# One graph layer and one expert layer on one core: order of the last count products, the second norm and the first expert products

### What does this kernel compute?

```python
def reference(x, src, dst, W, b_w, a, b_a, rw, rb, w1, b1, w2, b2):
    # 625 tokens of 512, 10000 edges
    h = layernorm(x) @ W + b_w
    w = exp(leaky_relu((h @ a[:512])[dst] + (h @ a[512:])[src] + b_a, 0.2))
    alpha = w / segment_sum(w, dst)[dst]
    x = x + segment_sum(alpha[:, None] * h[src], dst)
    n = layernorm(x)
    # router: a tree of 7 sigmoids gives the probabilities of 8 leaves
    leaf = ones((625, 1))
    for d in range(3):
        off, m = 2 ** d - 1, 2 ** d
        p = sigmoid(n @ rw[off:off + m].T + rb[off:off + m])
        leaf = (leaf[:, :, None] * stack([1 - p, p], axis=2)).reshape(625, 2 * m)
    g = gelu(einsum('nd,edh->neh', n, w1) + b1, approximate=False)   # 8 experts, 512 to 2048
    y = einsum('neh,ehd->ned', g, w2) + b2
    return x + einsum('ned,ne->nd', y, leaf)
```

### What does the change do?

The last two count steps are interleaved: blocks 2 to 4 of step 18, then blocks 0 and 1 of steps 18 and 19, then blocks 2 to 4 of step 19. One one-hot row of step 19 goes from ScalarE to VectorE, and ScalarE's exponentials, copies and first high part change places. The router's high and low weights (7 columns each) are packed into one 128-column weight, so that a product takes two matmuls of three; a [15 x 8] selection matrix adds the two halves and the bias in place of the 7-column transpose, and the exponential comes behind it. Transposes move between other products, the last one into a y_ps bank; two `classic` outputs go to y_ps banks. VectorE takes block 3's norm ahead of block 1's low part, and block 4's normalize ahead of block 3's low part. The loads of w1 pair 3 and w2 pair 2 are issued ahead of the broadcast of b2.

```diff
-ACT_ROWS = (1, 1, 2, 2, 2, 1, 1, 0, 0) + (1,) + (2,) * 10
+ACT_ROWS = (1, 1, 2, 2, 2, 1, 1, 0, 0) + (1,) + (2,) * 9 + (1,)
...
+TRANSPOSED = [r_ps[:, bank, :] for bank in (0, 1, 2, 0, 1, 1, 0, 2, 1)] + [y_ps[:, 3, :]]
+CLASSIC_OUT = [r_ps[:, 0, :], r_ps[:, 1, :], r_ps[:, 2, :], y_ps[:, 4, :], y_ps[:, 3, :]] + [r_ps[:, b, :] for b in range(3)]
... SyncE
             load_w1(0, 2)
+            sp.wait_ge(front_ready, FRONT_PIECES)
+            load_w1(0, 3)
+            load_w2(0, 2)
             sp.wait_ge(s_lo_ready, 4)
             (broadcast of b2)
-            sp.wait_ge(front_ready, FRONT_PIECES)
-            load_w1(0, 3)
-            load_w2(0, 2)
... ScalarE
             far(18)
+            act.wait_ge(scores_ready, 1)
+            exponentials(0)
             far(19)
-            act.wait_ge(scores_ready, 1)
-            for jb in range(3):
-                exponentials(jb)
+            exponentials(1)
+            exponentials(2)
             take_counts(2, 0)
             exponentials(3)
             take_counts(2, 1)
             exponentials(4)
-            for jb in (2, 3, 4):
-                take_counts(2, jb)
-            for jb in range(NB):
+            take_counts(2, 2)
+            attention_hi(0)
+            take_counts(2, 3)
+            take_counts(2, 4)
+            for jb in range(1, NB):
                 attention_hi(jb)
...
-            transposed_hi(NB + 3, NB + 4)
+            transposed_hi(NB + 3)
+            take_logits(0)
+            transposed_hi(NB + 4)
             transposed_raw(NB + 3, NB + 4)
+            take_logits(1)
+            (Exp of the tree's y_ps into e_neg)
... VectorE
             transposed_lo(NB, from_raw=True)
-            transposed_lo(NB + 1, from_raw=True)
             denominators(3, 4)
             second_layernorm(3)
+            transposed_lo(NB + 1, from_raw=True)
             transposed_lo(NB + 2)
             denominators(4, 5)
             second_layernorm(4)
-            transposed_lo(NB + 3)
             (xn of block 4)
+            transposed_lo(NB + 3)
             transposed_lo(NB + 4)
... TensorE
-            for i in range(15, 19):
+            for i in range(15, 18):
                 count_steps(i, gr=2)
-            count_steps(19, gr=2, last=True)
+            for part, blocks in (((18,), (2, 3, 4)), ((18, 19), (0, 1)), ((19,), (2, 3, 4))):
+                (waits for the one-hot tiles of part[-1])
+                for jb in blocks:
+                    for i in part:
+                        for c in range(STEP):
+                            m = count_chunk(i, c, jb, stop=i == 19 and c == STEP - 1)
...
-                if jb == 4:
-                    transpose_block(NB + 2)
                 m = attend(4, jb, (0, 1))
             m.then_inc(agg_done, 1)
+            transpose_block(NB + 2)
... router
-                    m = product(y_ps[:, hf, 0:nw], (rwt_hi[:, k, :], rwt_lo[:, k, :]),
-                                (xt_hi[:, k, cols], xt_lo[:, k, cols]), k == 0, k == DK - 1)
+                    pe.matmul(y_ps[:, hf, 0:nw], rwt_both[:, k, :], xt_hi[:, k, cols], start=k == 0, stop=False)
+                    m = pe.matmul(y_ps[:, hf, 0:nw], rwt_both[:, k, :], xt_lo[:, k, cols], start=False, stop=k == DK - 1)
... tree
-                    m = pe.transpose(y_ps[0:TB, 2, 8 * b:8 * b + 7], e_neg_t[:, b * TB:(b + 1) * TB], ident[0:7, 0:7])
+                    m = pe.matmul(y_ps[0:TB, 2, 8 * b:8 * b + 8], logits[:, b * TB:(b + 1) * TB], select[:],
+                                  start=True, stop=True)
... order of the first products
-            classic(0, 0, (0,))
-            transpose_block(NB + 3)
+            classic(0, 0, (0,), between=lambda: transpose_block(NB + 3))
             pe.wait_ge(rt_ready, 1)
             router(0)
-            pe.wait_ge(xt_raw_ready, 3)
             transpose_block(NB + 4)
+            classic(0, 1, (0,))
             pe.wait_ge(xt_ready, NB + 5)
-            pe.wait_ge(xt_raw_ready, NB)
             router(1)
-            classic(0, 0, (1,))
-            tree()
-            classic(0, 1)
+            classic(0, 0, (1,), between=tree)
+            classic(0, 1, (1,))
```

More of the change, by code:

```diff
@@ L93, in gnn_ffn_kernel @@
         leaf = sb(ctx, "leaf", [TB, NB, E])
-        rb_col = sb(ctx, "rb_col", [7, 1])
-        rb_neg = sb(ctx, "rb_neg", [7, 1])
+        logits = sb(ctx, "logits", [15, N])
+        select = sb(ctx, "select", [15, 8])
+        e_neg = sb(ctx, "e_neg", [TB, NB, 8])
         one_plus = sb(ctx, "one_plus", [TB, NB, 7])
@@ L119, in gnn_ffn_kernel @@
             bw_bc = xn[:, 4, :]
-            rwt = sb(gnn, "rwt", [P, DK, P])
-            rwt_hi = sb(gnn, "rwt_hi", [P, DK, P], F32R)
-            rwt_lo = sb(gnn, "rwt_lo", [P, DK, P], F32R)
+            rwt = sb(gnn, "rwt", [P, DK, 7])
+            rwt_both = sb(gnn, "rwt_both", [P, DK, P], F32R)
             ba_bc = sb(gnn, "ba_bc", [TB, 1])
@@ L170, in gnn_ffn_kernel @@
         z_b = sb(ctx, "z_b", [P, NT])
-        e_neg_t = z_b[0:7, 0:N]
         g = sb(ctx, "g", [P, 2, NT])
@@ L192, in gnn_ffn_kernel @@
         xn_ready = sem("xn_ready")
+        xn_last_ready = sem("xn_last_ready")
         tp_done = sem("tp_done")
@@ L210, in gnn_ffn_kernel @@
         hg_lo_ready = sem("hg_lo_ready")
-        rb_ready = sem("rb_ready")
+        logits_ready = sem("logits_ready")
         tree_done = sem("tree_done")
-        tree_read = sem("tree_read")
         cnt_done = sem("cnt_done")
@@ L225, in gnn_ffn_kernel @@
         sum_column_ready = sem("sum_column_ready")
+        select_ready = sem("select_ready")
         rt_hi_ready = sem("rt_hi_ready")
@@ L301, in _ @@
             load_w2(0, 1)
-            sp.wait_ge(consts_ready, CONSTS)
-            sp.dma_start(rwt[:, :, 0:7], rw_t.rearrange("p (k n) -> p k n", k=DK)).then_inc(ffn_vec_in, 16)
-            sp.dma_start(rb_col[:], rb.rearrange("(p n) -> p n", n=1)).then_inc(ffn_vec_in, 16)
+            sp.wait_ge(select_ready, 3)
+            sp.dma_start(rwt[:], rw_t.rearrange("p (k n) -> p k n", k=DK)).then_inc(ffn_vec_in, 16)
+            sp.dma_start(select[14:15, 0:7], rb.rearrange("(p n) -> p n", p=1)).then_inc(ffn_vec_in, 16)
             sp.dma_start(b1_sb[:], b1_t).then_inc(ffn_vec_in, 16)
@@ L351, in _ @@
             pool.memset(xt_raw[:, :, N:NT], 0.0).then_inc(consts_ready, 1)
-            pool.memset(rwt[:], 0.0).then_inc(consts_ready, 1)
+            pool.memset(rwt_both[:].bitcast(F32), 0.0).then_inc(consts_ready, 1)
             pool.memset(s_bc[:, N:NP], 0.0).then_inc(consts_ready, 1)
             pool.wait_ge(consts_ready, CONSTS)
+            pool.memset(logits[:], 1.0).then_inc(select_ready, 1)
+            pool.memset(select[:], 0.0).then_inc(select_ready, 1)
+            pool.wait_ge(select_ready, 2)
+            pool.tensor_tensor(select[0:14, 0:7], ident[0:14, 0:7], ident[0:14, 7:14], ALU.add).then_inc(select_ready, 1)
             pool.wait_ge(ve_ready, 1)
@@ L380, in transposed_hi @@
                     act.activation(xt_hi[:, :, b * TB:(b + 1) * TB],
-                                   r_ps[:, TP_BANK[i], 0:DK * TB].rearrange("p (k n) -> p k n", k=DK),
+                                   TRANSPOSED[i][:, 0:DK * TB].rearrange("p (k n) -> p k n", k=DK),
                                    ACT.Copy).then_inc(xt_hi_ready, 1)
@@ L469, in _ @@
             act.wait_ge(ffn_vec_in, 48)
-            act.activation(rwt_hi[:], rwt[:], ACT.Copy).then_inc(rt_hi_ready, 1)
+            act.wait_ge(consts_ready, CONSTS)
+            act.activation(rwt_both[:, :, 0:7], rwt[:], ACT.Copy).then_inc(rt_hi_ready, 1)
             act.wait_ge(sbc_done, 1)
@@ L489, in _, with take_logits @@
             exponentials(4)
-            for jb in (2, 3, 4):
-                take_counts(2, jb)
-            for jb in range(NB):
+            take_counts(2, 2)
[3 more added lines that the diff above has]
+            for jb in range(1, NB):
                 attention_hi(jb)
+            def take_logits(hf):
+                act.wait_ge(router_done, hf + 1)
+                n0, w = HALVES[hf][0], min(HALVES[hf][1], N - HALVES[hf][0])
+                act.activation(logits[0:14, n0:n0 + w], y_ps[0:14, hf, 0:w], ACT.Copy).then_inc(logits_ready, 1)
             def second_normalize(b):
@@ L508, in _ @@
             transposed_raw(NB + 2)
-            transposed_hi(NB + 3, NB + 4)
+            transposed_hi(NB + 3)
+            act.wait_ge(select_ready, 3)
+            take_logits(0)
+            transposed_hi(NB + 4)
             transposed_raw(NB + 3, NB + 4)
[L512 to L517, removed]
+            take_logits(1)
+            act.wait_ge(tree_done, 1)
+            act.activation(e_neg[:], y_ps[0:TB, 2, 0:8 * NB].rearrange("p (b n) -> p b n", b=NB), ACT.Exp,
+                           scale=-1.0).then_inc(e_neg_ready, 1)
             def hidden_hi(e, q, part):
@@ L538, in tile_b @@
                     act.wait_ge(classic_done, 4 * q + 4)
```

(71 more changed lines are left out.)

### What did one profiled run look like?

How to read it: one execution, slowest core, us unless ns; L and a number is a source line. 1 busy time by engine, 2 the same in 40 slices (tenths; PEclk the granted TensorE clock), 3 DMA queues, 4 the chain that set the end, 5 groups by cost and what they waited for, 6 DMA issues and landing times.

```text
span 956.9 us, 15023 instructions
## 1 busy us (share of the span) xinstructions
PE 942.1 (98%) x5318; PEld 846.2 (88%) x5318; DVE 701.8 (73%) x1320; ACT 502.8 (53%) x842; POOL 7.1 (1%) x25
## 2 busy tenths in 40 slices
PE   9999799999999999999999999999999999999998
PEld 8899788888888888888888888888888888888886
DVE  8997657777676777777677867777777777786774
ACT  7774545545545545545545555545555545555542
POOL 1000100000000000000000000000000000000000
PEclk9999999999999999999999999999999999999999
DMA  6200073232222222223222222222222322223201
GB/s 167 58 1 1 23 158 105 88 89 67 76 79 88 88 88 67 74 79 88 88 88 67 75 77 88 88 88 66 77 76 88 88 88 69 75 76 88 88 23 54
DMA packets 54782, 74.06 MB, mean 77 GB/s; under 512 B 3212, under 2 KB 36108, under 8 KB 54629
## 3 DMA queue, kind: packets, MB, share of 16 engines
q1 hardware_dynamic: 54704, 73.65, 26.5%
q10 hardware_dynamic: 50, 0.05, 0.0%
HBM read 72.41 MB, written 1.28 MB: 77 GB/s over the span
## 4 chain that ended last, share of the span: by engine, by line
PE 92%; DVE 4%; DMA 2%; ACT 1%; issue 0%; SPq 0%; DVEq 0%
PE y_ps L1077 15%; PE y_ps L1078 15%; PE y_ps L1079 15%; PE r_ps L1077 14%; PE r_ps L1079 14%; PE r_ps L1078 14%; PE y_ps L1091 3%; DMA w_raw<-in_w 2%; PE y_ps L1176 1%; DVE oh_src L675 1%; PE r_ps L1176 1%; DVE oh_dst L679 1%; PE r_ps L1085 0%; DVE xt_lo L663 0%; DVE s_lo L926 0%
## 5 line engine op out<-in xcount | busy, mean ns | idle before, releaser
L1077 PE MATMUL y_ps<-w_hi,h_hi 128*125 128x512 f32 x640 | 252.0, 394 | 0.0
L1078 PE MATMUL y_ps<-w_lo,h_hi 128*125 128x512 f32 x640 | 251.8, 393 | 0.0
L1079 PE MATMUL y_ps<-w_hi,h_lo 128*125 128x512 f32 x640 | 251.4, 393 | 0.0
L932 DVE TENSOR_TENSOR h_lo<-g,h_hi 128x314 fp32r<-128x314 f32 (+1 forms) x192 | 114.0, 594 | 142.0 <-ACT h_hi L523 142.0
L1079 PEld LDWEIGHTS y_ps<-w_hi,h_lo 128*125 128x125 f32 x640 | 118.5, 185 | 29.9
L1077 PEld LDWEIGHTS y_ps<-w_hi,h_hi 128*125 128x125 f32 x640 | 118.8, 186 | 9.5
L1078 PEld LDWEIGHTS y_ps<-w_lo,h_hi 128*125 128x125 f32 x640 | 118.5, 185 | 9.3
L1077 PE MATMUL r_ps<-s_hi,wt_hi 128*128 128x314 f32 x372 | 114.5, 308 | 0.9 <-DVE u L1010 0.9
L1079 PE MATMUL r_ps<-s_hi,wt_lo 128*128 128x314 f32 x372 | 115.1, 309 | 0.0
L1078 PE MATMUL r_ps<-s_lo,wt_hi 128*128 128x314 f32 x372 | 114.0, 306 | 0.0
L619 ACT ACTIVATE g<-z,b_now 128x314 f32<-128x314 f32 x62 | 34.6, 558 | 146.0 <-DVE z L1032 146.0
(11 more groups left out here) (163 smaller groups left out, 1588.4 us busy)
## 6 DMA issues: line engine op xcount, KB each, us to landing
w_raw<-in_w SPq DMA_DIRECT2D x128, 512.0 KB, 3.6
b_all<-in_b SPq DMA_DIRECT2D x1, 1920.0 KB
acc<-in_x SPq DMA_DIRECT2D x1, 1200.0 KB
out_x<-acc SPq DMA_DIRECT2D x5, 240.0 KB
xt_raw<-in_w_gnn SPq DMA_DIRECT2D x1, 1024.0 KB, 11.7
xn<-in_a_vec SPq DMA_DIRECT2D x2, 240.0 KB
xn<-in_b_w SPq DMA_DIRECT2D x1, 240.0 KB
b_all<-in_b SPq DMA_DIRECT2D x1, 80.0 KB
```

The source lines that it names most:

```text
L932: dve.tensor_tensor(h_lo[q % 2][:, tile, cols], g[:, tile, cols], h_hi[q % 2][:, tile, cols].bitcast(F32), ALU.subtract).then_inc(h_ready, 1)
L1077: pe.matmul(out_ap, lhs[0], rhs[0], start=start, stop=False, skip_group_check=onto)
L1078: pe.matmul(out_ap, lhs[0], rhs[1], start=False, stop=False, skip_group_check=onto)
L1079: return pe.matmul(out_ap, lhs[1], rhs[0], start=False, stop=stop, skip_group_check=onto)
```

### How fast was the old version?

| what | value |
|---|---|
| the profiled execution | 958.65 us, span 956.9 us, granted TensorE clock 0.996 |
| PE busy in the span | 942.1 us (98%) |
| DVE, ACT busy | 701.8 us (73%), 502.8 us (53%) |
| share of PE in the chain that ended last | 92% |
| 77 to 83 us (first `attend`) | PE busy 4.13 of 6.00 us, clock 0.89 |
| 97 to 105 us (second norm) | PE busy 5.04 of 8.00 us, clock 1.00 |
| 116 to 126 us (`classic`) | PE busy 10.00 of 10.00 us, clock 1.00 |

### Did it help?

Run time went down by 1.0%.

The changed kernel takes 947.97 us, the median of 5 runs (947.85 to 948.19), beside 958.07 us for the kernel before (957.37 to 959.04). The ratio is 0.9896, 95% interval 0.9885 to 0.9906: 10.1 us faster. The spans of the profiled executions, 956.9 and 946.2 us, are 10.7 us apart; that of the kernel before took 958.65 us, 0.6 us above its median.

What follows compares the result with a forecast made beforehand. TensorE, 98% busy, was taken to bound the kernel, so only its waits and slow stretches up to about 145 us could be won. Terms of 7.7 us less 0.5 us gave net 7.2 us: 950.3 us, range 947.5 to 953.5 us.

Steps and rivals of the forecast that it cites:

- Counts end block by block: First high attention part: start about 1.2 us sooner, plus 0.3 us for less time at a low clock; 1.5 us.
- Second norm and the third product: TensorE's 2.8 and 2.1 us waits for low parts of transposed tiles: earlier norms and a product moved ahead win 3.3 us.
- Packed router: Router: 8 of 24 matmuls go, at 0.15 us from start to start; 1.2 us.
- Clock: Between 105 and 116 us, clock 0.84 loses about 1.7 us; shorter gaps should give back 0.8 us.
- Loads ahead of the broadcast: First Strassen step: the 0.9 us wait from loads queued with the bias broadcast goes; 0.9 us.
- New short waits: Set against the gain: 0.5 us for the second logits copy's tree and outputs of banks 3 and 4 for ScalarE's gelus.
- One way to a slower end: Early products make TensorE wait for gelus and low weight parts, lowering its clock; about 960 us; slower given chance 0.03.

### Why was the prediction right, and what in it was wrong?

The forecast was 950.3 us with a range of 947.5 to 953.5 us, 7.2 us below the 957.49 us known then; the kernel took 947.97 us, from 958.07. Direction, range and mechanism (TensorE's waits and slow stretches up to 145 us are what can be won) held, but the sum of 7.2 us was 2.9 us short of the 10.1 us between the medians.

The main cause of the gain is that TensorE, which sets the end, no longer stands or runs slowly between 79 and 144 us: its waits there fell from 8.3 us to 2.5 us, and the granted clock from 105 to 116 us rose from 0.84 to 1.00. That this reaches the end hangs on the weight loads that were moved ahead of the broadcast of the second bias: with those loads alone put back the kernel took 954.70 us, so only some 3 of the 10 us remained. The parts depend on each other: put back one at a time against the 947.97 us, the end of the counts, VectorE's order, the place of the third product and the loads cost 0.7, 3.1, 1.7 and 6.7 us, 12.2 us in all.

- **Counts end block by block, 1.5 us.** This was 1.2 us for an earlier start of the attention and 0.3 us for less time at a low clock. The first attention product came 1.24 us sooner, but the 1.2 us was mis-sized: with that part alone put back the kernel took 948.66 us, 0.6 us more in the trace, since VectorE, not TensorE, paces the attention. Block 3's attention is 2.0 us ahead of the kernel before; the other 1.4 us is a stretch of low clock that the profiled execution of before had. The same wait brought none in the kernel before with only the two loads moved, nor in the changed kernel with the old end of the counts.
- **Second norm and the third product, 3.3 us.** The waits of 2.8 and 2.1 us for low parts of the transposed tiles became 1.4 and none, 3.5 us: right. VectorE's old order alone took the kernel to 951.06 us, and the third product moved behind the second router half alone to 949.65 us with a wait of 1.40 us, so both steps are shown by themselves.
- **Packed router, 1.2 us.** Sixteen router matmuls about 0.145 us apart instead of 24: right by the trace. It was not run by itself, so its share is argued from the distances.
- **Clock, 0.8 us, with the 0.3 us in the first term.** Mis-sized. In the profiled executions the 12 matmuls of the first expert product took 3.0 us before and 1.95 us after, with 0.3 us more at the transpose, and the low stretch in the attention was worth 1.4 us: about 2.8 us. With idle matmuls in those two waits of the kernel before, and nothing else, it took 956.72 us, 1.4 us less. Of 13 executions of the kernel before that were timed together, those with a mean clock of 0.997 or 0.998 took 956.95 to 957.36 us and those with 0.993 or 0.994 took 958.58 to 959.27 us; the changed kernel is at 0.999 or 1.000 in all five runs, and they lie within 0.34 us. What the clock gives is thus a matter of the execution, and the profiled one of the kernel before had two low stretches.
- **Loads ahead of the broadcast, 0.9 us.** This was the price of the part in the old timeline, and there it is about right: alone in the kernel before it is worth 0.5 us by the medians and 1.1 us in the trace. It is not what the part holds in the changed kernel; the sum did not suffer, since all parts were made together. The wait of 0.9 us in the first Strassen step is what is left when the broadcast is issued at 125.9 us and the Strassen step starts at 135.5 us. The rest of the change moves that step to 127.3 us but the broadcast only to 120.6 us, so with the loads behind it the wait was 4.5 us with a low clock after it, 6.7 us in all.
- **New short waits, 0.5 us against.** They did not come: from 110 us to the end the trace lists no wait of TensorE. But the tree itself became 0.5 us longer, so that the size of this term was right by luck.
- **Not foreseen.** The alike steps, after 135 us, are slightly faster; the prediction had put nothing there. From VectorE's ninth to its 121st z_b instruction (each step has two) the three kernels built on the one before took 730.4 us each, and the five on the changed one 729.3 to 729.6 us: 1.1 us, or 0.15%, though order and shapes are the same there. The packing changed the sizes of buffers, and so probably addresses; no run isolates that, and the cause is open.

In the profiled pair, 10.7 us apart, the sum of 7.2 us was 3.5 us short. The clock had 1.7 us too little, the counts 0.6 us too much, the waits for low parts 0.2 us too little, and the alike steps brought 1.1 us; the last 1.1 us is in gaps of 0.1 to 0.4 us, the largest around the last transpose. Against the medians 0.6 us of it falls away, as the profiled execution of the kernel before was that much slower than its median.

One way to a slower end had been forecast: TensorE running ahead into waits for its weights. In good part it is what happened with the two loads put back.

### What carries over to other kernels?

Price a part of a change in the timeline that the other parts leave, not in the old one: two moved loads were worth 0.5 to 1.1 us alone and 6.7 us together with what made TensorE early. When work on the bounding engine moves ahead, list the transfers it will meet sooner and what stands ahead of them in their queue. Where TensorE has several waits of about two to three microseconds, as here (1.9, 2.1 and 2.8 us), count some of the low clock behind them as part of the price, and treat it as a chance and not as a fixed sum.

### What was not expected of the hardware?

A wait of a given length does not decide the clock. Behind the wait of 1.87 us for the first high attention part, the profiled execution of the kernel before had 16 matmuls 0.215 us apart instead of 0.12. The changed kernel with the old count end had none behind the same wait, nor had the kernel before with only the two loads moved. Behind the wait of 2.07 us for block 4's low part it was the reverse: the kernel before ran at full clock, and it had a low stretch with only the two loads moved, and again with idle matmuls in its first two long waits. Starts of the same 314-column matmul are 0.26 us apart where the granted clock is 0.50 (106 to 109 us in the kernel before) and 0.145 us where it is 1.00: two levels, 1.2 and 2.4 GHz. The Trainium skill, "TensorE: Matmul & The Clock Gate", section "What's actually happening", says that there are two such states and that recent activity picks one; the traces agree on the two levels.

The broadcast of 2.0 MB keeps a 0.5 MB load behind it in the queue for 15.5 us, where such a load takes 3.6 us when it is ahead.
